# Turned score maxima sent inside SBUF to their rows by six small transfers, instead of a store to DRAM and two loads

### What does this kernel compute?

```python
xn = layernorm(x)
# attention: 16 heads of 8, rotary q and k, causal, window of 64 keys
scores = einsum('bhqd,bhkd->bhqk', q, k) * hd ** -0.5
allow = (j <= i) & (abs(i - j) <= 64)
attn = softmax(where(allow, scores, -inf))
att = (attn @ v).reshape(B, T, C) @ Wproj.T + bproj
# experts: 8 experts, the top 2 of each token, D = 128, H = 512
gates = xn @ gate_w.T + gate_b
weights, indices = top_k(gates, 2); weights = softmax(weights)
for e in range(8):
    w_e = sum(weights * (indices == e))
    out += w_e * (gelu(xn @ w1[e] + b1[e]) @ w2[e] + b2[e])
return x + att + out
```

### Which lines change?

The DRAM tensor `maxima`, its semaphores and the step `mget` are gone. `mput` now issues six transfers, each from 16 partitions of `mT` (16 times 256 bytes) to one row of `QK` (4 KB). They raise the semaphore of the loads by 6 x 16 = 96. The wait for the row's earlier reader (`e_st`) moves to `mput`. `FREE` and `maxima()` placed no step, since `FREE` equals `NP`.

```diff
--- before.py
+++ after.py
@@ -35,7 +35,6 @@
 WE = 512 + 512 + 4 + 128
 AHEAD = 9
 FIRST = -22
-FREE = NP
 SOON = 12
 RT = (0, 22, 40, NT)
 NRT = len(RT) - 1
@@ -64,7 +63,7 @@
 
     first = ((), (), (), (("yT", -7),))
     middle = ((("add", 20), ("out", -4), ("mput", 4), ("residual", -8)), (("hi", 19),),
-              (("norm_y", -6), ("rest", 18), ("mget", 2), ("expand", 2)), (("rope", 21), ("mid", 17)))
+              (("norm_y", -6), ("rest", 18), ("expand", 2)), (("rope", 21), ("mid", 17)))
     late = ((("turn_qk", 20), ("lo", 16), ("write", 16)), (("turn_o", -5), ("write", 15)),
             (("qk", 22), ("turn_y", -6), ("vload", 6), ("msplit", 6)), (("lo", 17), ("load", 13), ("proj", -7), ("turn_m", 5)))
 
@@ -119,13 +118,7 @@
 
             if what in ("lo", "write") and (d == (17 if what == "lo" else 16)) != ((q + d) // 4 < SOON):
                 continue
-            if 0 <= (q + d) // 4 < (FREE if what in ("turn_m", "mput", "mget") else NP):
-                order.append((what, (q + d) // 4))
-
-    def maxima(q):
-
-        for what, d in (("mput", 5), ("turn_m", 6), ("mget", 3)):
-            if (q + d) % 4 == 0 and FREE <= (q + d) // 4 < NP:
+            if 0 <= (q + d) // 4 < NP:
                 order.append((what, (q + d) // 4))
 
     def pieces(k):
@@ -177,7 +170,6 @@
         for k in range(NRT):
             if q - routed(k) == 9:
                 order.append(("count", k))
-        maxima(q)
         if q == 4 * CUT - 1:
             held = [o for o in order if o in (("load", (q + 13) // 4), ("vload", (q + 5) // 4))]
             order = [o for o in order if o not in held]
@@ -226,7 +218,6 @@
 
     Dst = [nc.dram_tensor(f"stack_{i}", (2, 6, P, 256), bf16).ap() for i in range(3)]
     Vd = nc.dram_tensor("values", (NT * P, P), f32).ap()
-    Md = nc.dram_tensor("maxima", (2, 3 * 32, P), bf16).ap()
     Xs = nc.dram_tensor("slots_x", (NE * CAP + (NS - 64) * SL, W), f32).ap()
 
 
@@ -363,7 +354,6 @@
         d_w = [semaphore(f"d_w{i}") for i in range(3)]
         d_r = [semaphore(f"d_r{i}") for i in range(NQ)]
         d_m = [semaphore(f"d_m{i}") for i in range(2)]
-        d_v = [semaphore(f"d_v{i}") for i in range(2)]
         d_e = [semaphore(f"d_e{i}") for i in range(4)]
         d_ew = [semaphore(f"d_ew{i}") for i in range(NW)]
         d_ey = [semaphore(f"d_ey{i}") for i in range(4)]
@@ -686,7 +676,7 @@
                     b, t, c = a[0] // 4, a[0] // 2 % 2, a[0] % 2
                     s = b % NQ
                     B = stb(a[0])
-                    e.wait_ge(d_m[b % 2], 32 * (b // 2 + 1))
+                    e.wait_ge(d_m[b % 2], 96 * (b // 2 + 1))
                     if a[0] == TWO + 1:
                         e.wait_ge(v_mx, NU)
                     elif a[0] > TWO + 1:
@@ -1198,22 +1188,16 @@
                     s2 = b % 2
                     e.wait_ge(e_mt, b + 1)
                     if b >= 2:
-                        e.wait_ge(d_v[s2], 16 * (b // 2))
+                        e.wait_ge(d_m[s2], 96 * (b // 2))
                     e.activation(mT[:, s2, :], ps[0:96, 5, 0:64].bitcast(bf16), ACT.Copy).then_inc(a_mt, 1)
                     e.wait_ge(a_mt, b + 1)
-                    if b >= 2:
-                        e.wait_ge(d_m[s2], 32 * (b // 2))
-                    e.dma_start(Md[s2], mT[:, s2, :]).then_inc(d_v[s2], 16)
-                elif what == "mget":
-                    b = a[0]
-                    s2 = b % 2
-                    e.wait_ge(d_v[s2], 16 * (b // 2 + 1))
                     if b >= NQ:
                         e.wait_ge(e_st, 4 * (b - NQ) + 4)
                     for g in range(2):
-                        e.dma_start(QK[64 * g + 48:64 * g + 51, b % NQ, 0, :],
-                                    Md[s2].rearrange("(a h) q -> a (h q)", a=3)[:, g * 2048:(g + 1) * 2048]
-                                    ).then_inc(d_m[s2], 16)
+                        for i in range(3):
+                            r = 64 * g + 48 + i
+                            e.dma_start(QK[r:r + 1, b % NQ, 0, :].rearrange("o (h q) -> o h q", q=P),
+                                        mT[32 * i + 16 * g:32 * i + 16 * g + 16, s2, :]).then_inc(d_m[s2], 16)
                 elif what == "ones":
                     n, g = divmod(a[0], 2)
                     e.wait_ge(p_cb, 1)
```

### Where does the old version spend its time?

One profiled execution on the slowest core, in us unless ns is written; L12 is line 12 of the kernel. 1 busy time (PEld: TensorE's weight loads), 2 busy tenths in 40 slices (PEclk: granted clock), 3 DMA queues, 4 the chain that ended last, 5 costly groups with the idle time before them and its releaser, 6 DMA issues.

```text
span 688.2 us, 26358 instructions
## 1 busy us (share of the span) xinstructions
PE 627.6 (91%) x10179; PEld 507.7 (74%) x10179; DVE 473.7 (69%) x1312; ACT 359.0 (52%) x686; POOL 378.9 (55%) x489
## 2 busy tenths in 40 slices
PE   6676999988999999999999899999999999999774
PEld 2555667666776666777778799999999999996553
DVE  7869898979997887888894344444544444447674
ACT  1354766645665656666665344444444444355452
POOL 1775378676774767666712455555555555454533
PEclk9699999989999999999999999999999999999997
DMA  9678866966889887687887887777687767676888
GB/s 263 194 199 235 246 193 184 255 199 189 253 233 254 240 233 214 192 237 211 246 242 219 232 249 239 240 237 252 221 251 235 244 226 244 228 204 186 259 254 247
DMA packets 156235, 157.92 MB, mean 229 GB/s; under 512 B 20224, under 2 KB 131096, under 8 KB 156112
## 3 DMA queue, kind: packets, MB, share of 16 engines
q1 hardware_dynamic: 141576, 135.29, 67.7%
q0 software_dynamic: 8416, 17.51, 7.4%
q10 hardware_dynamic: 6120, 3.43, 1.9%
HBM read 102.19 MB, written 58.61 MB: 234 GB/s over the span
## 4 chain that ended last, share of the span: by engine, by line
PE 67%; DVE 13%; DMA 10%; issue 5%; POOL 2%; SPq 1%; ACT 1%; ACTq 0%; DVEq 0%; POOLq 0%
PE ps L797 16%; PE ps L784 15%; PE ps L732 7%; PE ps L667 5%; DVE mx L1045 4%; PE ps L640 4%; PE ps L674 3%; PE ps L716 3%; DMA maxima<-mT 3%; PE ps L709 2%; PE ps L651 2%; DMA xn<-slots_x 2%; PE ps L760 2%; PE ps L770 2%; PE ps L705 2%
## 5 line engine op out<-in xcount | busy, mean ns | idle before, releaser
L1348 POOL DMA_INDIRECT chosen_y<-xn,to x135 | 129.2, 957 | 134.8 <-DVE xn L1107 110.7
L1249 ACT ACTIVATE hb<-ps,xn 128x256 f32<-128x256 f32 x284 | 113.3, 461 | 141.1 <-PE ps L784 141.1
L1045 DVE TENSOR_REDUCE mx<-ps 128x8 f32<-128x1024 f32 x128 | 156.4, 1222 | 41.3 <-PE ps L674 40.4
L1227 ACT ACTIVATE PT<-ps 128x1024 f32<-128x1024 f32 x128 | 131.0, 1024 | 81.7 <-PE ps L716 80.7
L1342 POOL DMA_INDIRECT slots_x<-xn,pos x128 | 129.6, 1013 | 67.3 <-PE ps L716 45.2
L797 PEld LDWEIGHTS ps<-xn,hb 128*128 128x128 f32 x1080 | 131.1, 192 | 3.5 <-ACT hb L1249 0.2
L797 PE MATMUL ps<-xn,hb 128*128 128x128 f32 x1080 | 132.1, 275 | 0.0
L784 PE MATMUL ps<-xn 128*128 128x256 f32 (+1 forms) x568 | 128.5, 369 | 0.0
L784 PEld LDWEIGHTS ps<-xn 128*128 128x128 f32 x568 | 99.1, 190 | 9.9
L732 PE MATMUL ps<-PT,V 128*32 128x64 f32 (+1 forms) x3072 | 85.4, 244 | 2.8 <-issue 1.6
L1101 DVE TENSOR_TENSOR xn<-ps,xn 128x256 f32<-128x256 f32 x71 | 29.2, 411 | 81.0 <-PE ps L797 80.8
(11 more groups left out here) (150 smaller groups left out, 862.9 us busy)
## 6 DMA issues: line engine op xcount, KB each, us to landing
xn<-experts SPq DMA_DIRECT2D x71, 578.0 KB, 3.9
QK<-stack SPq DMA_DIRECT2D x128, 192.0 KB
stack<-sp SPq DMA_DIRECT2D x64, 192.0 KB
xn<-slots_x SPq DMA_DIRECT2D x64, 132.0 KB
stack<-sp SPq DMA_DIRECT2D x64, 128.0 KB
xn<-chosen_y SPq DMA_DIRECT2D x32, 256.0 KB, 5.2
stack<-sp SPq DMA_DIRECT2D x64, 64.0 KB
Vc<-values SPq DMA_DIRECT2D x32, 128.0 KB
```

The lines of the kernel that those rows point to most:

```text
L1045: e.tensor_reduce(mo[:, :, :, c, t], ps[:, 0:2, :].rearrange("p g (h k) -> p g h k", k=P), AX.X, ALU.max, negate=True).then_inc(v_mx, 1)
L1227: e.activation(PT[:, u % 2, :], ps[:, stb(u):stb(u) + 2, :].rearrange("p c k -> p (c k)"), ACT.Exp, scale=SCALE).then_inc(a_exp, 1)
L1249: e.activation(hb[:, s, c, 0:m], ps[:, 2 * s + c // 2, (c % 2) * SL:(c % 2) * SL + m], ACT.Gelu, bias=b1b[:, i % NW, c:c + 1]).then_inc(a_ ...
L1348: e.indirect_dma_start(out=Ys, out_offset=bass.IndirectOffsetOnAxis(ap=to[:, i % 4, j:j + 1], axis=0), in_=yb[:, i % 4, j, :], in_offset=N ...
```

### How long did it take before?

| | before |
|---|---|
| median of 3 runs | 688.14 us (686.15 to 690.28) |
| profiled execution: time, span | 690.0 us, 688.2 us |
| granted TensorE clock, mean | 0.975 |
| PE (matmul) busy | 627.6 us, 91% |
| DVE busy | 473.7 us, 69% |
| POOL busy | 378.9 us, 55% |
| ACT busy | 359.0 us, 52% |
| DMA, mean | 229 GB/s, 157.92 MB, 156235 packets |
| queue q10 (ScalarE's DMA) | 6120 packets, 3.43 MB, 1.9% |

### What did the forecast say?

TensorE was taken to bound the attention stages, with ScalarE's lateness stalling it. From 688 us, 6.5 us came off for the dropped hop and 13 us were added for stalls, about 694; predicted 693 us, range 679 to 705.

### Did it help?

The edit cost 17.7% of the run time.

The changed kernel took 813.31 us (median; 805.29 to 816.53) beside 689.87 us before: a ratio of 1.177, 95% interval 1.173 to 1.182. The forecast was 693 us, at most 705.

A forecast was written before the change was run, and what follows sets the result against it.

The forecast's parts named there:

- TensorE sets the pace and ScalarE's lateness becomes TensorE's: Attention stages: TensorE runs almost without a wait; late PT from ScalarE stalls it, scoresT starting 0.6 us late.
- The price of an issue, taken as 0.28 us: ScalarE at the old store's place: issue time hardly depends on size; six in a row take about 1.7 us.
- the 13 us that the forecast had for its stalls: TensorE stalls from the six issues: +11 us over 26 blocks ahead of the experts, +2 us for 6 behind.
- A third of the stalls ahead of 180 us absorbed by VectorE: Blocks ahead of the experts: VectorE paces many units up to about 180 us, so 16 us of stalls becomes +11 us.
- The second hop goes, and 5.6 us with it: TensorE's four waits for the loads, nearly all behind the experts, vanish: 5.6 us back, plus about 1 us at the start.
- The strongest way to the other side: Small transfers issue in 0.1 us or so, or stalls fall into slack: 681 us; faster by over 0.5% given 0.33.

### Why was the prediction wrong: an issue inside SBUF takes 0.61 us, and the stall behind six of them takes the clock down too?

The main cause: ScalarE, which must write the exponentials `PT` of one unit before TensorE may start the `scoresT` of the next, now issues six transfers in a row in between. They hold it 3.7 to 5.1 us a block (median 4.0), where one store held it 0.32 us. TensorE waits some 3 us in each of the 32 blocks (72.9 us in 24 waits for `PT`, 17.2 us in 7 for `xnT`, another tile that ScalarE writes, and once 3.4 us), and its granted clock falls behind these waits. With the old store and loads left as they were and ScalarE merely kept busy 3.9 us at that place, the kernel took 818.24 us beside 693.96, a ratio of 1.177 like that of the change. With the same six transfers sent two by two in three units it took 699.17 us, a ratio of 1.006.

Point by point:

- **TensorE sets the pace and ScalarE's lateness becomes TensorE's.** Right. The forecast's reckoning was that six issues of 1.7 us in all would delay `scoresT` by 0.6 us, so everything beyond about 1.1 us counts in full. Put the measured 3.78 us of one block into it and it gives 2.7 us; the trace shows 2.78 us. The mean hold of 4.1 us gives 3.0 us, and the waits for `PT` were 3.0 us on average (72.9 / 24). With six stores to DRAM in a row in place of the one, the mean hold of 3.3 us gives 2.2 us, and the average was 2.2 us (51.1 / 23).
- **The price of an issue, taken as 0.28 us.** This is the term that failed. It came from a load out of DRAM and a store to DRAM and was carried over to transfers inside SBUF, six in a row. Those took 0.51 us for the first of a block and 0.61 us for each behind it (medians), so 3.7 us or more instead of 1.7. Two things make the price. One is the form: a run that added, behind the store, one transfer with the store's exact shape but a destination in SBUF measured 0.60 us for it and 0.32 us for the store; one of 16 partitions took 0.61 us, so the size does not count. The other is the place: in the run with six stores to DRAM in a row, the first took 0.31 us and each behind it 0.44 us. Like against like, source and destination both in SBUF cost 0.51 us beside 0.31 as the first and 0.61 beside 0.44 behind another. That the price of an issue hardly depends on its size was right (24 KB to DRAM 0.32 us, 4 KB 0.31 us). The kernel before held a warning, in eight small transfers inside SBUF, of another shape; here the rows of that line:

```profile
L1220 ACTq DMA_DIRECT2D QK<-cb_s x8: 734/748/902, 46.7 to 64.7; - x8
```

  Taking six times 0.61 us instead of 1.7 us would have given 2.6 us or more a block, 68 to 83 us over 26 to 32 blocks, and a forecast of slower beyond doubt. A hold of about the forecast's size cost about the 13 us that the forecast had for its stalls: with three issues in that place (1.6 us at the median; both old hops kept) the kernel took 707.5 us in one run, 13.5 us more than before.
- **A third of the stalls ahead of 180 us absorbed by VectorE.** Not seen. From 60 to 180 us TensorE waited 21.0 us for ScalarE in eight waits (15.6 us in 6 for `xnT`, 5.4 us in 2 for `PT`), one for each burst that fell there. VectorE was busy 106.0 us of 120 before and 83.8 us after; it came to wait as well.
- **The clock was not in the sum.** This is the second thing left out, and it is nearly half of the loss. TensorE ran the same 10179 matmuls before and after, in 627.6 and in 681.7 us: 54.1 us more busy time. The rest of the span, in which it stood, grew from 60.6 to 129.6 us, by 69.0 us. Together that is the 123.1 us between the two spans. The clock can account for the first part: its mean fell from 0.975 to 0.899, and 627.6 us times 0.975 / 0.899 is 680.7 us, an estimate. The windows view from 180 to 300 us (window, length, busy us of PE, PEld, DVE, ACT and POOL, granted clock, DMA share, GB/s), before, changed, with ScalarE kept busy instead, and spread over three units:

```profile
180.00:300.00 120.00, 114.98 (x2869) 83.13 (x2867) 103.68 (x163) 73.83 (x113) 79.14 (x77) 0.99 0.83 232
```

```profile
180.00:300.00 120.00, 94.23 (x1994) 65.52 (x1982) 78.88 (x136) 51.69 (x79) 57.76 (x59) 0.84 0.60 175
```

```profile
180.00:300.00 120.00, 94.50 (x2042) 65.90 (x2034) 80.87 (x140) 82.85 (x129) 58.87 (x60) 0.86 0.64 177
```

```profile
180.00:300.00 120.00, 111.42 (x2773) 79.88 (x2769) 101.43 (x158) 72.28 (x110) 77.16 (x75) 1.00 0.82 227
```

  What such a fall looks like in one block of the changed kernel, some 2 us behind the stall, beside the matmuls of the same line in a block of the kernel before:

```profile
221.08 2.08 PE L630 MATMUL ps<-wq_s,xnT 128*128 128x256 f32 x4
```

```profile
221.19 1.13 PE L640 MATMUL ps<-wq_s,xnT 128*128 128x256 f32 x4
```

  The four matmuls take 2.08 us instead of 1.13, nearly twice as long, as at the lower of the two clock levels (1.2 GHz instead of 2.4). The median of these 128 matmuls went from 379 to 634 ns. The Trainium skill's TensorE: Matmul & The Clock Gate, Part 1, says that the array is throttled by default and that "activity releases the throttle"; by that rule a TensorE made to stand in each block pays twice, for the stall and for the matmuls behind it, and the trace agrees (granted clock 0.84 beside 0.99 from 180 to 300 us).
- **The second hop goes, and 5.6 us with it.** Right in kind. No wait of TensorE for the maxima is left in the changed kernel, but a gain of that size doesn't show beside 93.5 us of waits for `PT` and `xnT` (72.9 + 17.2 + 3.4), of which the kernel before had 1.7. Where the last two transfers left two units later, 4.8 us of these waits were back.
- **The strongest way to the other side** was that small transfers issue in 0.1 us each. No transfer of the maxima, in any run, issued in less than 0.227 us.

The Trainium skill's DMA: Bandwidth & Descriptors, Issuing engines are not separate DMA queues, calls the time that a sequencer takes to initiate a DMA "usually small relative to the DMA itself". One transfer agrees with it: 0.51 or 0.61 us of issue, beside 3.9 to 5.8 us in the pieces of the chain of the spread kernel that wait for these transfers, of which the longest and the shortest are

```profile
231.88 5.80 DMA QK<-mT
...
654.16 3.91 DMA QK<-mT
```

What decides here is where the time falls: six such issues add up on an engine that TensorE waits for, and the holding, not the moving, is the price.

How the loss grows with the hold is uneven. With 1.2 us at each of three places (medians here) the ratio was 1.006; with 1.6 us about 1.02 (one run, 707.5 beside 693.96 us), with no loss of clock; with six small stores, 3.4 us, 1.130; with 4.0 us, 1.177. Why an issue within SBUF takes longer than one to DRAM, why one behind another takes longer than the first, and why 19 of the 192 in the changed kernel took 0.7 to 2.0 us is left open: the runs price it, and show no mechanism.

### What carries over to other kernels?

Before DMAs are put on an engine that computes, find what it must do next and how long that may wait, and take the price of an issue from a row of the same form and the same place (here, alone or first: 0.24 us from DRAM, 0.32 us to DRAM, 0.51 us within SBUF; behind another: 0.27 to 0.30, 0.44 and 0.61 us), times their number. What exceeds the slack counts in full, once per repetition, and a TensorE that had no pauses can pay again by its clock. If such transfers are wanted, spread them: the same six cost 17.7% in one place and 0.6% in three.

### What did the runs show of the hardware?

- Issuing a DMA from ScalarE, medians: 0.32 us for 96 partitions of 256 bytes to DRAM; 0.27 us for one row of 4 KB from DRAM; 0.60 us for the 96 partitions within SBUF, behind another issue; 0.61 us for 16 partitions within SBUF, folded into a row or not, and 0.51 us where it is the first; 0.75 us for three rows of 16 pieces, broadcast within SBUF.
- A store of 16 partitions to DRAM took 0.31 us as the first of six, like one of 96 partitions alone (0.32 us), and 0.44 us behind another: the bytes do not count, the place does.
- A stall of TensorE of about 3 us in each block of some 14 us brought its mean granted clock from 180 to 300 us from 0.99 down to 0.84 where DMA issues on ScalarE made it, and to 0.86 where plain copies did; with the two added transfers inside SBUF the waits for `PT` were 0.9 us on average (18.0 us in 21), and the clock stayed at 1.00.
